# The gate of the last batch multiplied into the down weights instead of into the sums

### What does this kernel compute?

```python
mod = silu(c) @ ada_w.T + ada_b                      # one row of 6 x 128 for each batch
shift_msa, scale_msa, gate_msa, shift_mlp, scale_mlp, gate_mlp = jnp.split(mod, 6, axis=1)
h = _modulate(_layernorm(x), shift_msa, scale_msa)
x = x + gate_msa[:, None, :] * _attention(h, padding_mask, qkv_w, qkv_b, proj_w, proj_b)
h = _modulate(_layernorm(x), shift_mlp, scale_mlp)
h = gelu(h @ fc1_w.T + fc1_b, approximate=True) @ fc2_w.T + fc2_b      # 128 -> 512 -> 128
x = x + gate_mlp[:, None, :] * h
```

### What does the change do?

Ahead of the last four matmuls, POOL makes a copy of the down weights in which every output channel is multiplied by the gate of batch 15; it lies in a part of `k_pad` that the attention no longer reads. TensorE takes these weights for batch 15, so that its sums come out gated, and VectorE only adds `xb` to them. The other 15 batches are handled as before.

```diff
+        w2_last = k_pad[:, 0, 0:G].rearrange("p b n -> p (b n)")
...
+            def down_last():
+                pe.wait_ge(s["d_w2"], 1)
+                for f in range(FC):
+                    ins = mm(bank(5)[:, 3], hid[1][:, f, 3], w2_last[:, C * f:C * f + C],
+                             start=(f == 0), stop=(f == FC - 1), skip_group_check=True)
+                ins.then_inc(s["d_M2"], 1)
...
             pe.wait_ge(s["d_gm"], 3)
-            m_down("d_", 3, "fc2", 5, (3,))
+            down_last()
...
             d_residual(3, 2, 1)
-            d_residual(3, 3, 1)
+            dve.wait_ge(s["d_M2"], 2 * 3 + 3)
+            dve.wait_ge(s["d_xb"], B)
+            v.tensor_tensor(xs[:, B - 1], bank(5)[:, 3], xb[:, B - 1], ALU.add).then_inc(s["d_res"], 1)
...
             root(3, 3, s["d_pow"])
             d_bias(B - 1)
+            pool.wait_ge(s["c_T"], B)
+            for f in range(FC):
+                ins = p.tensor_tensor(w2_last[:, C * f:C * f + C], w("fc2", C, C * f), gate[:, B - 1, 1, :], ALU.mult)
+            ins.then_inc(s["d_w2"], 1)
```

More of the change, by code:

```diff
@@ L147, in build @@
             c_S c_max c_NT c_nm c_nms0 c_nms1 c_T c_exp c_PV c_oT c_T2 c_rden c_on c_T3 c_onT c_pr c_at c_ga c_res c_st
-            d_pow d_xn d_xb d_T d_h d_M1 d_gelu d_raw d_g0 d_M2 d_gm d_gp d_res""".split()
+            d_pow d_xn d_xb d_T d_h d_M1 d_gelu d_raw d_g0 d_M2 d_gm d_w2 d_gp d_res""".split()
         s = {n: sem(n) for n in names}
```

### Where does the old version spend its time?

The page is one execution under the profiler, slowest core; times in us unless marked ns, Lnnn a source line. Parts: engine busy times, 40 slices in busy tenths (PEclk is TensorE's granted clock), DMA queues, the critical chain, the costliest instruction groups (busy, mean ns, idle before and its releaser), DMA issues.

```text
span 181.4 us, 5682 instructions
## 1 busy us (share of the span) xinstructions
PE 173.0 (95%) x2250; PEld 133.1 (73%) x2250; DVE 122.4 (67%) x374; ACT 113.1 (62%) x243; POOL 100.3 (55%) x187
## 2 busy tenths in 40 slices
PE   6989999999999999999999989999999999999994
PEld 6866876778476698878778866787678765768593
DVE  6899869859306269585776777887788855661334
ACT  7426786793972830577757766676866878946600
POOL 8939999878850205934546642975087466470000
PEclk9999999999999999999999999999999999999999
DMA  4993000211900300101011001010000000001103
GB/s 105 405 411 129 4 0 14 62 26 58 405 0 4 117 0 5 60 5 63 1 63 63 5 4 63 6 65 2 5 5 2 5 5 0 4 0 58 61 0 116
DMA packets 4277, 10.91 MB, mean 60 GB/s; under 512 B 540, under 2 KB 1260, under 8 KB 3948
## 3 DMA queue, kind: packets, MB, share of 16 engines
q1 hardware_dynamic: 3788, 8.83, 13.6%
q10 hardware_dynamic: 464, 1.73, 2.5%
HBM read 7.24 MB, written 1.09 MB: 46 GB/s over the span
## 4 chain that ended last, share of the span: by engine, by line
PE 81%; POOL 11%; DVE 4%; ACT 2%; issue 2%; POOLq 0%; DVEq 0%
PE ps L305 16%; PE ps L292 13%; PE ps L359 10%; PE ps L340 9%; PE ps L376 8%; POOL xn L1109 3%; POOL xb L1095 3%; PE ps L386 3%; PE ps L433 3%; POOL rstd L1090 2%; PE ps L230 2%; PE ps L396 2%; PE ps L317 2%; PE ps L324 2%; PE ps L391 2%; PE ps L320 2%
## 5 line engine op out<-in xcount | busy, mean ns | idle before, releaser
L976 DVE TENSOR_REDUCE nm<-ps 128x8 f32<-128x1024 f32 x32 | 37.7, 1218 | 8.7 <-PE ps L340 8.7
L696 ACT ACTIVATE shared<-ps 128x1024 f32<-128x1024 f32 x32 | 31.0, 1021 | 15.3 <-PE ps L359 15.3
L1090 POOL TENSOR_TENSOR rstd<-var_eps,half 128x4 f32<-128x4 f32 x16 | 16.3, 1018 | 36.0 <-DVE var_eps L820 19.2
L305 PEld LDWEIGHTS ps<-W,hid 128*128 128x128 f32 x256 | 29.6, 192 | 1.7 <-issue 1.4
L305 PE MATMUL ps<-W,hid 128*128 128x128 f32 x256 | 30.3, 276 | 0.0
L292 PE MATMUL ps<-hT,W 128*128 128x512 f32 x56 | 25.9, 596 | 0.0
L663 ACT ACTIVATE hid<-ps,W 128x512 f32<-128x512 f32 x28 | 18.2, 695 | 6.7 <-PE ps L292 6.7
L340 PEld LDWEIGHTS ps<-k_pad,q_pad 32*128 32x128 f32 x512 | 15.8, 186 | 8.3 <-issue 7.8
L622 ACT ACTIVATE hT<-ps,shift,scale 128x128 f32<-128x128 f32 x44 | 16.9, 466 | 7.1 <-PE ps L230 7.1
L340 PE MATMUL ps<-k_pad,q_pad 32*128 32x128 f32 x512 | 18.8, 283 | 1.4 <-ACT shared L696 1.4
L359 PE MATMUL ps<-q_pad,k_pad 32*128 32x128 f32 x512 | 18.8, 282 | 0.5
(11 more groups left out here) (132 smaller groups left out, 321.3 us busy)
## 6 DMA issues: line engine op xcount, KB each, us to landing
gate<-gates SPq DMA_DIRECT2D x1, 2048.0 KB, 6.9
xs<-x SPq DMA_DIRECT2D x4, 256.0 KB, 5.3
gate<-mask ACTq DMA_DIRECT2D x1, 1024.0 KB, 10.2
q_pad<-apT SPq DMA_DIRECT2D x4, 256.0 KB, 2.4
k_pad<-apT SPq DMA_DIRECT2D x4, 256.0 KB, 2.6
W<-weights SPq DMA_DIRECT2D x1, 768.0 KB, 11.2
out<-xs SPq DMA_DIRECT2D x3, 256.0 KB, 2.4
W<-weights SPq DMA_DIRECT2D x1, 512.0 KB, 7.5
```

The costliest lines, as they stand in the source:

```text
L305: ins = mm(bank(o_bank)[:, j], hid[g % 2][:, f, j], w(w2, C, C * f), start=(f == 0), stop=(f == FC - 1), skip_group_check=True)
L696: a(pT[b % 2][:, 2 * e:2 * e + 2], ps[:, 4 * e:4 * e + 2, :].rearrange("n r (t q) -> n r t q", t=4), ACT.Exp, scale=HD ** -0.5).then_inc(s ...
L976: v.tensor_reduce(nm[b % 2][:, 8 * e:8 * e + 8], ps[:, 2 * e:2 * e + 2, :].rearrange("n r (t k) -> n (r t) k", t=4), AX.X, ALU.max, negate ...
L1090: p.tensor_tensor(rstd[:, k, G * g:G * g + G], var_eps[:, k, G * g:G * g + G], half[:, 0:G], ALU.pow)\
```

### How fast was the old version?

| | us |
|---|---|
| median of 3 runs | 183.45 |
| lowest, highest | 182.68, 183.99 |
| the profiled execution: its own time | 183.18 |
| its span in the trace | 181.4 |
| PE busy (share of the span) | 173.0 (95%) |
| DVE busy | 122.4 (67%) |
| ACT busy | 113.1 (62%) |
| POOL busy | 100.3 (55%) |
| granted TensorE clock, mean | 0.998 |

### What did the forecast say?

The prediction took TensorE to bound the kernel where the change acts, followed by a short VectorE tail. Removing 0.30 + 0.02 = 0.32 us from 183.45 us gave 183.13 us, forecast as 183.1 us, range 182.5 to 183.8 us.

### Did it help?

The kernel needs nearly the same time, 0.33% less.

| | before | changed |
|---|---|---|
| median of 22 runs, us | 183.15 | 182.38 |
| lowest, highest, us | 182.48, 184.06 | 182.16, 183.80 |
| the profiled execution: own time, span, us | 183.18, 181.4 | 182.38, 180.6 |
| POOL busy, us | 100.3 | 101.9 |
| DVE busy, us | 122.4 | 122.2 |

The ratio is 0.9967, with a 95% interval of 0.9951 to 0.9982: the kernel became faster by 0.18% to 0.49%, which on 183.15 us is 0.60 us (0.33 to 0.90 us). The medians themselves lie 0.77 us apart and the lowest runs 0.32 us. The changed kernel's median lies 0.12 us under the low end of the range given, while the kernel before had a median of 183.15 us in these runs instead of the 183.45 us that the sum started from; the ratio put on 183.45 us gives 182.84 us.

The account below looks back on a forecast made before the run.

Parts of the forecast that it names:

- TensorE bounds the end, and the tail behind it decides: At the kernel's end: 64 down-projection matmuls run 7.16 us without a gap, then gate multiply 0.30 us and add 0.29 us.
- The gain is 0.30 + 0.02 = 0.32 us: In the tail after the last matmul: the last gate multiply and its issue go, 0.32 us or 0.17% off.
- the change would hardly be seen: In the measured times: a gain of 0.17% would hardly show, as runs of the kernel before spread over 1.3 us.
- POOL has the time: On POOL, idle from 162.21 us: four multiplies take about 2.1 us, ending near 164.4 us; TensorE needs them around 178.2 us.
- POOL and VectorE do not hurt each other where it counts: Beside VectorE's group 0 work, followed by 3.97 us idle: slack expected; mutual slowing or added instructions losing 0.6 us gives 183.7 us.
- The spread of 1.3 us was taken as noise without a cause: Across whole runs of the kernel before: times spread over 1.3 us, used only to say the gain would hardly show.

### Why was the prediction right, and what of the measured gain it did not explain?

The main cause of the gain is the one VectorE instruction that left the tail. Behind the last matmul the kernel before had a gate multiply (0.30 us), an add (0.29 us) and 0.02 us of issue ahead of each; the changed one has the add alone, and the time from the last matmul's end to the last add's end fell from 0.64 to 0.31 us. The measured times: 183.15 us before and 182.38 us after as medians of 22 runs, and a ratio of 0.9967. A second set of runs gave 182.82 and 182.49 us. Four measurements bear the cause out:

- with only this instruction left out, and no POOL work, the kernel took 182.57 us against 183.11 us, ratio 0.9980 (0.9954 to 1.0005), and its lowest run was 0.33 us lower;
- with the instruction put back into the changed kernel the median rose from 182.49 to 182.74 us and the lowest run from 182.22 to 182.55 us, that of the kernel before being 182.54 us; the ratio went from 0.9972 (0.9945 to 1.0000) to 0.9992 (0.9970 to 1.0015), two intervals that overlap;
- with the POOL multiplies alone, and the gate multiply kept, the ratio was 1.0019 (0.9997 to 1.0042);
- three more such multiplies in the chain cost 0.6% (0.36 to 0.85%), or 0.22 to 0.52 us each, with 0.32 us each in the trace.

The traces say it most sharply. From the start of the first real work, the transposes at 9.1 to 10.2 us, to the end of the last add it is 169.64 to 169.67 us in the four traces with the one gate multiply, and 169.30 and 169.43 us in the two of the changed kernel.

The steps of the prediction, one by one:

- **TensorE bounds the end, and the tail behind it decides.** Right. The last 64 matmul pieces of the trace take 7.16 us with the plain weights and 6.25 + 0.91 = 7.16 us with the last eight read from the scaled copy. The prediction took these 64 for matmuls of the last group. A float32 matmul stands in the trace as two pieces, so they are 32 matmuls, 16 of the third group and 16 of the last. Nothing in the sum rests on that.
- **The gain is 0.30 + 0.02 = 0.32 us.** Right for the tail: 0.32 to 0.33 us in the traces, and 0.32 us between the lowest runs in both sets (182.48 to 182.16 and 182.54 to 182.22). The measured ratio of 0.9967 (0.9951 to 0.9982) is larger than the forecast 0.9983, which its interval just misses. A second set with the changed kernel gave 0.9972 (0.9945 to 1.0000). The median of 182.38 us lies under the range of 182.5 to 183.8 us; the sum had started from 183.45 us, a median of only three runs, where 22 gave 183.15 us. That the change would hardly be seen did not hold: the interval of the first ratio leaves out 1.
- **POOL has the time.** Right, with the price a little too high: the four multiplies took 1.70 us and not about 2.1, and ended at 163.42 us in the changed kernel, 13.6 us before TensorE turns to the matmuls that read the scaled weights (177.03 us). The prediction had put these matmuls at around 178.2 us. In the trace of the kernel before the last four fill the stretch from about 177.7 us to 178.65 us, so their start lies half a microsecond ahead of that; with such a margin it made no difference.
- **POOL and VectorE do not hurt each other where it counts.** The outcome is right and the place was missed. The prediction looked at VectorE's work for the first group of batches. What POOL lengthened was the work ahead of it, the four normalisations of the last group, from 1.52 to 1.84 us. They are what TensorE transposes next, once all four are there. They were ready at 162.68 us and TensorE loaded them at 163.01 us; of a margin of 0.66 us (162.80 to 163.46 us in the kernel before) half was left. The Trainium skill, "GPSIMD Engine Reference", in the table of the engine's properties, says that GpSimd shares its interfaces to SBUF with VectorE, and that they contend when VectorE's instruction has two SBUF inputs or runs in a mode that uses both ports. The traces fit that on VectorE's side. The four normalisations took 1.83 or 1.84 us in the four traces with the POOL multiplies and 1.52 us in the four without, while each POOL multiply took 0.46 us, as POOL's work before it did. That the shared interfaces are the reason, and in which mode VectorE ran, the traces do not show.
- **The spread of 1.3 us was taken as noise without a cause.** This is the step that was missing. It has a cause in the traces, the start of the kernel, and that cause is large enough for the rest of the measured gain.

TensorE warms up with the same matmuls at 1.51 us in every trace, but the moment at which they become fast differs from one execution to the next. In the kernel before a weight load of a warm-up matmul takes 192 ns at the shortest and 333 ns at the median; in the changed kernel the median is 192 ns; in a second trace of the changed kernel none of the 32 is under 286 ns. The groups of the warm-up matmuls in the three traces, kernel before, changed, and changed once more (duration ns min/median/max, first and last start us):

```profile
L433 PE MATMUL ps<-ident x32: 275/421/581, 1.5 to 8.4; 128*128 128x128 f32 x32
```

```profile
L441 PE MATMUL ps<-ident x32: 274/275/582, 1.5 to 7.9; 128*128 128x128 f32 x32
```

```profile
L441 PE MATMUL ps<-ident x32: 421/421/580, 1.5 to 10.0; 128*128 128x128 f32 x32
```

Across eight traces of six programs the first transposes start between 9.11 and 10.21 us. From there to the last matmul it is 169.0 to 169.1 us in seven of them, with and without the change (169.35 in the eighth, where the transposes themselves still ran slow). So one execution gains or loses up to 1.1 us at its start, over three times the change's effect, and 0.40 of the 0.44 us between the first two traces' last matmuls were this.

How late the matmuls become fast is one of two things that set the start. In the two latest traces (10.20 and 10.21 us) the warm-up stayed slow to its end and TensorE went from it to the transposes without a pause. In the kernel before and in the kernel with the POOL work alone (9.62 and 9.89 us) small matmuls behind the first warm-up, whose result VectorE needs, ended last, at 7.25 and 7.41 us. In the other four, the first trace of the changed kernel among them (9.11 to 9.37 us), these had ended earlier, and the chain of waits ran from the landing of x at 5.34 to 5.56 us through VectorE's statistics of it. So an earlier turn to fast matmuls moved the start only as far as the statistics of x allowed: VectorE went on at 7.27 us behind the small matmuls in the kernel before, and at 7.03 us behind its statistics in the changed one.

The changed program, traced again, started 0.98 us later than in its first trace, and its last matmul ended at 179.31 us, later than that of the kernel before. That this is the clock going from its lower to its higher level is a reading of the durations: the granted clock of these stretches reads 1.00 throughout and shows no rise. The Trainium skill, "TensorE: Matmul & The Clock Gate", Part 1, says that the array's clock steps from 1.2 to 2.4 GHz once it is busy, at a moment that varies by 0.5 us either way from run to run. The durations fit the step and its varying, but not the size: in the changed kernel's first trace the loads took 191 ns from 5.67 us on, and in its second 286 ns or more still at 9.8 us, over 4 us later, although TensorE had been busy without a pause since 1.51 us.

What stays open is why the first set showed more than 0.32 us: its medians lie 0.77 us apart, and the ratio makes it 0.60 us (0.33 to 0.90 us). Chance at the start can do a good part of it. The traced executions that began late (first transposes at 10.2 us) took 183.49 and 183.77 us, and in the first set 5 of 22 runs of the kernel before took 183.87 us or more, while 1 of 22 of the changed one took 183.80 us and no other more than 182.96 us. In the second set such late runs were 3 of 12 of the changed kernel (183.49 us or more) and 8 of 23 of the kernel before (183.88 us or more), and the medians lie 0.33 us apart. Without the late runs the means of the two kernels lie 0.46 us apart in the first set and 0.30 us in the second. An excess also appeared where nothing but the gate multiply was left out: that kernel's median lies 0.54 us under that of the kernel before, so the excess does not need the POOL work or the scaled weights. But the start was not traced over many executions of both kernels, so a small difference in how often they start late isn't excluded.

### What carries over to other kernels?

A multiply by a channel factor that stands between the last matmul and the last store can be folded into the weights of that matmul, when an idle engine has weights and factor early. In the traces the gain was the link's duration and issue in the chain, here 0.32 us of 183. Only the last batch was tried; for the others, whose gate multiplies run beside later matmuls, the same argument promises nothing. Before two traces are compared, line them up at the first real work and at the last matmul: here a difference of 0.40 us was there before any changed code ran, and the lowest runs (0.32 us apart) told the effect better than two spans (0.8 us apart). Look at what the helping engine runs beside, as its neighbour may be the one that feeds the critical engine.

### What did the runs show of the hardware that was not expected?

- Ten warm-up matmuls (20 pieces) at the start took 3.88 us in one execution and 4.63 us in another, and the first real work started between 9.11 and 10.21 us, after the warm-up, the small matmuls behind it or the statistics of x, whichever ended last. The runs of the kernel before spread over 1.6 us, from 182.48 to 184.06 us.
- VectorE's normalisations of 128x128 in SBUF, with one tile as input, took 0.46 us each on average beside POOL's two-input multiplies (1.84 us for four), and 0.38 us each on average when POOL worked beside them for only the first 0.9 us (1.52 us for four).
- Reading the down weights from a tile that POOL had written made no difference to the matmuls: 275 ns for one in either case.
